# A decoder block on one core: engine programs as one list each, in smaller pieces, and the sorted rows loaded in four transfers

**Profiler page.** One profiled execution on the slowest core, in us unless ns is written; L12 is line 12 of the kernel. 1 busy time (PEld: TensorE's weight loads), 2 busy tenths in 40 slices (PEclk: granted clock), 3 DMA queues, 4 the chain that ended last, 5 costly groups with the idle time before them and its releaser, 6 DMA issues.

```text
span 272.4 us, 3513 instructions
## 1 busy us (share of the span) xinstructions
PE 188.1 (69%) x1066; PEld 122.6 (45%) x1066; DVE 158.8 (58%) x437; ACT 88.2 (32%) x227; POOL 104.3 (38%) x190
## 2 busy tenths in 40 slices
PE   3689999996939795957985068978427057872442
PEld 2277755563516362716874036747214034431221
DVE  1127767979794979581672072062397353599831
ACT  0065444452612452323422023543301014651121
POOL 9740107343550423120443540210433822764533
PEclk9999999999977999799999559999955759998557
DMA  7993051000000000040244700101100200110011
GB/s 199 316 348 128 2 215 56 2 1 0 23 0 0 20 2 19 2 150 6 93 166 167 250 22 0 40 3 37 39 19 0 58 20 0 39 40 0 0 39 39
DMA packets 16273, 17.44 MB, mean 64 GB/s; under 512 B 2928, under 2 KB 13696, under 8 KB 16256
## 3 DMA queue, kind: packets, MB, share of 16 engines
q1 hardware_dynamic: 13328, 14.57, 16.1%
q0 software_dynamic: 768, 2.10, 2.4%
q10 hardware_dynamic: 2160, 0.56, 1.1%
HBM read 7.79 MB, written 5.77 MB: 50 GB/s over the span
## 4 chain that ended last, share of the span: by engine, by line
PE 38%; DVE 30%; issue 10%; DMA 8%; POOL 6%; ACT 4%; SPq 1%; ACTq 1%; POOLq 0%; DVEq 0%
PE bank L1190 16%; PE bank L1248 7%; PE bank L1395 4%; PE bank L1410 4%; DMA w_qk<-in_L_attn_Wk 3%; PE bank L1185 2%; DVE rcos L835 2%; DMA yg<-ys_d,pos 2%; DVE newton L826 2%; DVE newton L825 2%; DMA xs<-xs_d 2%; POOL rstd L361 2%; DVE stats L887 2%; PE bank L1292 2%; POOL yg L407 1%
## 5 line engine op out<-in xcount | busy, mean ns | idle before, releaser
L1248 PE MATMUL bank<-qx,kT 128*128 128x512 f32 x64 | 33.3, 646 | 13.3 <-DVE probs L857 12.0
L1190 PE MATMUL bank<-f_w,oT 128*128 128x512 f32 (+4 forms) x80 | 31.8, 549 | 5.8 <-ACT oT L643 5.8
L358 POOL TENSOR_SCALAR rstd<-agg 128x1 f32<-128x1 f32 x24 | 5.7, 239 | 70.7 <-DVE agg L889 70.3
L572 ACT ACTIVATE qx<-bank,con 32x256 f32<-32x256 f32 x64 | 26.3, 458 | 15.9 <-PE bank L1185 15.3
L1190 PEld LDWEIGHTS bank<-f_w,oT 128*128 128x128 f32 x80 | 16.2, 213 | 19.3 <-issue 8.9
L1248 PEld LDWEIGHTS bank<-qx,kT 128*128 128x128 f32 x64 | 11.8, 197 | 28.7 <-issue 26.4
L344 POOL TENSOR_TENSOR rsin<-qk,rope_tab 128x256 f32<-128x256 f32 x16 | 12.5, 802 | 31.8 <-ACT qk L555 31.7
L857 DVE TENSOR_TENSOR probs<-bank,con 128x512 f32<-128x512 f32 x32 | 21.5, 686 | 5.4 <-PE bank L1248 5.0
L958 DVE TENSOR_TENSOR rsin<-rcos,bank 128x512 f32<-128x512 f32 (+1 forms) x8 | 5.0, 620 | 27.3 <-ACT rcos L620 27.3
L1410 PE MATMUL bank<-slot_w,rsin 128*128 128x256 f32 x56 | 14.9, 409 | 8.2 <-DVE rsin L958 8.2
L1190 PE MATMUL bank<-w_qk,xT 128*128 128x512 f32 x32 | 17.2, 665 | 2.2 <-DMA w_qk<-in_L_attn_Wk 2.2
(11 more groups left out here) (149 smaller groups left out, 410.6 us busy)
## 6 DMA issues: line engine op xcount, KB each, us to landing
slot_w<-ctxT SPq DMA_DIRECT2D x14, 256.0 KB, 2.3
xs_d<-xs SPq DMA_DIRECT2D x2, 896.0 KB, 8.3
xs<-xs_d SPq DMA_DIRECT2D x2, 896.0 KB, 5.3
ys_d<-qkr SPq DMA_DIRECT2D x6, 256.0 KB, 2.2
x_sb<-in_x SPq DMA_DIRECT2D x4, 256.0 KB, 7.6
ctx_sb<-in_ctx SPq DMA_DIRECT2D x1, 1024.0 KB, 11.2
out<-x_sb SPq DMA_DIRECT2D x8, 128.0 KB, 1.7
con<-shape_constants SPq DMA_DIRECT2D x1, 402.5 KB, 3.1
```

The costliest lines, as they stand in the source:

```text
L358: eng.tensor_scalar(rstd[:, n, i:i + 1], agg[:, n, i, 1:2], LN_EPS, None, ALU.add)\
L572: eng.activation(qx[rr, i % 2, :, 2 * r + par, :], two(bank[2][rr, 0:2 * P]), ACT.Copy, scale=con[rr, C_PARITY + par:C_PARITY + par + 1]). ...
L1190: last = eng.matmul(dst, lhsT[:, k, :], w[:, k, :], start=(k == 0), stop=(k == KT - 1))
L1248: eng.matmul(bank[3 + g % 2][:, :], kT[:, i % 2, g // 2, :], qx[:, i % 2, g // 2, 4 * (g % 2):4 * (g % 2) + 4, :].rearrange("p h n -> p (h ...
```

**Old kernel.**

| | before |
|---|---|
| median of three runs | 273.94 us (273.74 to 274.32) |
| profiled execution, its own time | 274.79 us |
| span of that execution's trace | 272.4 us |
| busy in the span | PE 188.1 us (69%), DVE 158.8 (58%), POOL 104.3 (38%), ACT 88.2 (32%) |
| mean granted TensorE clock | 0.876 of full speed |
| chain that ended last, by engine | PE 38%, DVE 30%, issue 10%, DMA 8%, POOL 6%, ACT 4% |
| load of `xs` (896 KB), issue to landing | 5.3 us, twice |
| a 256 KB transfer of the same kind | 2.2 us (`ys_d`), 2.3 us (`slot_w`) |

**Task.**

```python
# 1: linear attention, 16 heads of 16, chunks of 128 tokens, a state carried from chunk 0 to chunk 1
q, k, v = silu(x @ Wq), silu(x @ Wk), x @ Wv          # q, k are then rotated
scores = einsum('bthd,bshd->bhts', qi, ki) * D[None]
o_intra = einsum('bhts,bshd->bthd', scores, vi)
o_inter = einsum('bthd,bhde->bthe', qi * decay_q, S)
xg = (o * sigmoid(x @ Wg1 @ Wg2)) in groups of 16
x = layernorm(x + (xg * rsqrt(mean(xg * xg) + EPS) * weight) @ Wo)
# 2: each token goes through one of 4 experts, chosen by its token id
y = (silu(x @ Wg[e].T) * (x @ Wu[e].T)) @ Wd[e]       # all three are slices of ctx
x = layernorm(x + y)
# 3: along the axis of length 4: a convolution of two steps, projections, a choice of one of 2 slots
#    for each head, causal products of q and k among the 4 steps, their sum over v, a norm, silu gate
x = layernorm(x + (silu(g) * head_norm(o)) @ Wout)
```

**Modification.** Functions are cut smaller: `norm_o` becomes `square_o` and `root_o`; `proj_qkv` becomes `proj_qk` and `proj_v`; `transpose_qk` becomes `turn_q` and `turn_k`; `attend(i)` becomes `attend(i, g)` for each of four groups of heads, each of which now signals `o_made` (waits on it count in fours); `transpose_experts`, the gate projections, the copies of experts, `step_in`, the router weights and the centring of the values are single pieces too. `attention_round` is no longer called: each engine's whole program is one flat list of these pieces in a new order. No arithmetic instruction is added or removed. The load of `xs` becomes four transfers, one for each item, with a semaphore each; for the second half each waits only for its own item of the first. Of the lists only parts are shown.

```diff
@@ -284,9 +284,11 @@
             def load_slots(c):
                 eng.wait_ge(S_(f"scattered{c}"), 16 * L)
-                if c:
-                    eng.wait_ge(S_("xsT_made"), len(ITEMS))
-                eng.dma_start(xs[:, :, :], xs_d[c][:, :].rearrange("(s q) d -> q s d", q=P)).then_inc(S_("xs_in"), 16)
+                for m, (s0, s1) in enumerate(ITEMS):
+                    if c:
+                        eng.wait_ge(S_("xsT_made"), m + 1)
+                    eng.dma_start(xs[:, s0:s1, :], xs_d[c][s0 * P:s1 * P, :].rearrange("(s q) d -> q s d", q=P))\
+                       .then_inc(S_(f"xs_in{c}{m}"), 16)
...
@@ -493,46 +498,85 @@
                     eng.tensor_scalar(shift[:, n:n + 1], agg[:, 2, n, 0:1], rstd[:, 2, n:n + 1], -1.0,
                                       ALU.mult, ALU.mult).then_inc(S_("shift"), 1)
...
+            scatter(1)
+            scale_o(2)
+            ln_rstd(0, 2)
+            scale_o(3)
+            scatter(2)
+            scale_o(4)
+            ln_rstd(0, 3)
+            scatter(3)
+            scale_o(5)
             scale_o(6)
+            ln_rstd(0, 4)
+            scatter(4)
+            ln_rstd(0, 5)
+            scale_o(7)
             scatter(5)
             ln_rstd(0, 6)
-            scale_o(7)
             scatter(6)
             ln_rstd(0, 7)
             scatter(7)
-            for l in range(L):
-                gather(l)
-            for l in range(L):
-                ln_rstd(1, l)
+            gather(0)
+            gather(1)
+            gather(2)
+            gather(3)
+            ln_rstd(1, 0)
+            ln_rstd(1, 1)
+            ln_rstd(1, 2)
+            ln_rstd(1, 3)
             route_weights(0)
             weigh_values(0)
+            gate_values(0)
+            scale_values(0)
+            gather(4)
             route_weights(1)
-            gate_values(0)
+            gather(5)
+            gather(6)
+            gather(7)
+            ln_rstd(1, 4)
             weigh_values(1)
-            scale_values(0)
+            ln_rstd(1, 5)
             gate_values(1)
+            ln_rstd(1, 6)
+            root_of_last(0)
+            ln_rstd(1, 7)
+            route_weights(2)
...
@@ -871,12 +961,16 @@
                 eng.tensor_tensor(heads(og[:, i % 2, :]), heads(bank[1][:, :], 32)[:, :, 0:HD],
                                   heads(gate[:, i, :]), ALU.mult).then_inc(S_("gated"), 1)
-            def norm_o(i):
+            def square_o(i):
                 eng.wait_ge(S_("gated"), i + 1)
                 eng.tensor_tensor(osq[:, i % 2, :], og[:, i % 2, :], og[:, i % 2, :], ALU.mult)\
                    .then_inc(S_("o_squared"), 1)
                 eng.wait_ge(S_("o_squared"), i + 1)
+                if i:
+                    eng.wait_ge(S_("o_rstd"), i)
                 eng.tensor_reduce(oms[:, :], heads(osq[:, i % 2, :]), AX.X, ALU.add).then_inc(S_("o_ms"), 1)
+            def root_o(i):
                 eng.wait_ge(S_("o_ms"), i + 1)
                 if i >= 2:
                     eng.wait_ge(S_("o_normed"), i - 1)
...
@@ -1087,93 +1193,195 @@
                 for l in range(l0, l1):
                     ln_stats(2, L * c + l, x3[:, l, :])
-            def scale1(i):
-                ln_apply(0, i, h1[:, i, :], x1[:, i % 2, :], "h1_done")
...
+            residual1(0)
+            gate_o(1)
+            mask_scores(2, 2)
+            square_o(1)
+            mask_scores(2, 3)
+            copy_kT(3)
+            scale1(0)
+            root_o(1)
+            rope_cos(5)
+            mask_scores(3, 0)
+            rope_add(5)
+            mask_scores(3, 1)
+            decay_state(3)
+            mask_scores(3, 2)
+            copy_kT(4)
+            gate_o(2)
+            square_o(2)
+            mask_scores(3, 3)
+            mask_scores(4, 0)
+            rope_cos(6)
+            residual1(1)
...
+            square_o(6)
+            mask_scores(7, 2)
+            mask_scores(7, 3)
+            root_o(6)
+            residual1(4)
+            gate_o(7)
             activate(0)
+            scale1(4)
             residual1(5)
-            gate_o(6)
-            norm_o(6)
+            square_o(7)
+            root_o(7)
             activate(1)
             scale1(5)
-            gate_o(7)
             residual1(6)
-            norm_o(7)
+            scale1(6)
             activate(2)
-            scale1(6)
-            activate(3)
             residual1(7)
             scale1(7)
+            activate(3)
             residual2(0)
             residual2(1)
             scale2(0)
+            residual2(2)
             conv_step(0)
+            activate(4)
             scale2(1)
-            residual2(2)
+            scale2(2)
             residual2(3)
-            scale2(2)
             scale2(3)
-            activate(4)
             conv_step(1)
             activate(5)
+            pair_weights(0)
             pair_dots(0)
-            pair_weights(0)
-            conv_step(2)
+            activate(6)
             weigh_pairs(0)
             weigh_values(0)
-            activate(6)
+            conv_step(2)
+            activate(7)
             sum_values(0)
-            conv_step(3)
             head_var(0)
             head_rstd(0, 0)
-            activate(7)
+            conv_step(3)
             pair_dots(1)
             pair_weights(1)
+            residual2(4)
             weigh_pairs(1)
             weigh_values(1)
...
+            def proj_qk(i):
                 if i == 0:
-                    eng.wait_ge(S_("xT_copied"), 2)
                     eng.wait_ge(S_("wqk_in"), 32)
                 else:
                     eng.wait_ge(S_("qk_silu"), i)
-                project(bank[0][:, :], xt, w_qk[:, :, :]).then_inc(S_("qk_made"), 1)
+                eng.wait_ge(S_("xT_copied"), max(i, 1) + 1)
+                project(bank[0][:, :], xT[:, :, i * P:(i + 1) * P], w_qk[:, :, :]).then_inc(S_("qk_made"), 1)
+            def proj_v(i):
                 if i == 0:
                     eng.wait_ge(S_("wv_in"), 16)
                 else:
                     eng.wait_ge(S_("v_copied"), i)
                 if i >= 3:
...
@@ -1249,28 +1477,27 @@
                            qx[:, i % 2, g // 2, 4 * (g % 2):4 * (g % 2) + 4, :].rearrange("p h n -> p (h n)"),
                            start=True, stop=True).then_inc(S_("scores_made"), 1)
-            def attend(i):
-                if i:
-                    eng.wait_ge(S_("oT_copied"), i)
-                else:
-                    eng.wait_ge(S_("gate_sig"), TILES)
-                eng.wait_ge(S_("v_copied"), i + 1)
+            def attend(i, g):
+                if g == 0:
+                    if i:
+                        eng.wait_ge(S_("oT_copied"), i)
+                    else:
+                        eng.wait_ge(S_("gate_sig"), TILES)
+                    eng.wait_ge(S_("v_copied"), i + 1)
+                    if i >= L:
+                        eng.wait_ge(S_("state"), KT * (i - L + 1))
+                eng.wait_ge(S_("probs"), 4 * i + g + 1)
                 if i >= L:
-                    eng.wait_ge(S_("state"), KT * (i - L + 1))
-                for g in range(4):
-                    eng.wait_ge(S_("probs"), 4 * i + g + 1)
-                    if i >= L:
-                        for n in range(4):
-                            h = 4 * g + n
-                            eng.matmul(bank[5][32 * n:32 * n + 32, g * P:(g + 1) * P],
-                                       state[:, i - L, h // 8, 32 * (h % 8):32 * (h % 8) + 32],
-                                       qx[:, i % 2, h // 8, h % 8, :], start=True, stop=False)
                     for n in range(4):
                         h = 4 * g + n
-                        last = eng.matmul(bank[5][32 * n:32 * n + 32, g * P:(g + 1) * P], v_sb[:, i % 3, h, :],
-                                          probs[:, i % 2, h, :], start=(i < L), stop=True)
+                        eng.matmul(bank[5][32 * n:32 * n + 32, g * P:(g + 1) * P],
+                                   state[:, i - L, h // 8, 32 * (h % 8):32 * (h % 8) + 32],
+                                   qx[:, i % 2, h // 8, h % 8, :], start=True, stop=False)
+                for n in range(4):
+                    h = 4 * g + n
+                    last = eng.matmul(bank[5][32 * n:32 * n + 32, g * P:(g + 1) * P], v_sb[:, i % 3, h, :],
+                                      probs[:, i % 2, h, :], start=(i < L), stop=True)
                 last.then_inc(S_("o_made"), 1)
...
@@ -1474,65 +1696,198 @@
                     project(bank[4][:, (l - l0) * D:(l - l0 + 1) * D], fT[:, l - l0, :, :], f_out[:, :, :])\
                         .then_inc(S_("fout_made"), 1)
-            for i in range(TILES - 1):
-                attention_round(i)
-            transpose_qk(7)
-            attend(6)
-            for g in range(4):
-                scores(7, g)
+            turn_wg1()
+            transpose_x(0)
+            transpose_x(1)
+            make_wg()
+            proj_v(0)
```

(317 more changed lines are left out.)

348 lines of the change are left out of this document (192 added, 156 removed).

**Effect.** Faster: a run takes 19.1% less time than it did.

The changed kernel takes 222.37 us (220.85 to 222.68, four runs), the kernel before took 274.13 us beside it: a ratio of 0.8089 with a 95% interval of 0.805 to 0.8128, so 51.8 us less.

A forecast was written before the change was run, and what follows sets the result against it. No engine is full; the order in which lists wait for one another bounds the kernel. Terms 9 + 2.5 + 7 + 2 + 1 - 1 + 1 = 21.5 us take 273.9 to about 252.5, put at 254 us, between 244 and 266.

The forecast's parts named there:

- waits that it could not see: Whole kernel: some of the gain lost to unseen waits of the new order, so 254 us instead of about 252.5.
- Both large terms: Attention rounds, 9 us from less slack; second gathers, 7 us from issuing the first one earlier.
- half of the slack of six rounds is 9 us: Attention rounds: PE works ahead during DVE's root steps, saving about 1.5 of 2.8 us slack in each of six.
- the work itself does not shrink: Attention rounds: only slack goes; the work, some 11 us of each 13.8 us round at DVE's share, stays.
- The four loads give 2.5 us.: Load of xs: a quarter lands in about 2.3 us, the whole took 4.92, so PE begins about 2.5 us earlier.
- The second gathers give 7 us: Second gathers, placed right behind group 0's scaling on POOL: issue near 203 instead of 212.46, 7 of 9.5 us counted.
- expert items ahead of the projections 2 more: Expert layer: second expert items pulled ahead of the first projections store their outputs earlier, by perhaps 2 us.
- Start 1 us: Start of the kernel: projecting v and the gate while q and k weights load gives about 1 us.
- router weights take it back: Start of the kernel: moving router weights ahead of the attention costs the 1 us gained there.
- the end 1 us: Last 55 us: the work is a chain through all engines, and the change is worth 1 us.
- Held back by an early piece that waits for late data, 279 us.: Slower case, chance 0.10: early piece delays each of eight rounds by 1.5 us, half the gathers' gain; about 279 us.

**Why the prediction was wrong.**

It forecast 254 us, by a sum of 21.5 us (273.9 less that is 252.4, written as about 252.5) and 1.5 us more for waits that it could not see; measured were 222.4, below its range of 244 to 266. The direction and both places, the attention rounds and the second gathers, were right. Both large terms were too small: the attention rounds by half, and the stage of the second gathers by more than half, mainly because the order of the expert items was counted at 2 us.

**The main cause.** The gain is the order of the lists. With every list put back in its old order, but the finer pieces and the four loads kept, the kernel took 271.2 us beside 275.2 of the kernel before. From there the new order of the attention rounds alone gave 21.8 us (249.4, one run), the new order behind them alone 24.0 us (247.2, one run), and both together reach about 222. Engines that work through their lists in order had kept one another waiting by turns. In the stretch of masked scores the kernel before shows on PE (line, engine, operation, count, busy and mean ns, idle before and what ended it), and on DVE:

```profile
L1248 PE MATMUL bank<-qx,kT 128*128 128x512 f32 x62 | 32.5, 647 | 13.3 <-DVE probs L857 12.0 <-ACT qx L572 1.4
L900 DVE TENSOR_TENSOR x<-bank,x_sb 128x256 f32<-128x256 f32 x5 | 2.1, 424 | 6.6 <-PE bank L1190 6.6
L857 DVE TENSOR_TENSOR probs<-bank,con 128x512 f32<-128x512 f32 x32 | 21.5, 686 | 5.4 <-PE bank L1248 5.0
```

PE stood 12.0 us at the third score of a round, whose bank DVE had not masked, because DVE had its chain of roots and the rotation of another tile ahead of it; then DVE stood 6.6 and 5.0 us for projections and scores that PE had not been able to start. The changed kernel has the same groups as:

```profile
L1476 PE MATMUL bank<-qx,kT 128*128 128x512 f32 x62 | 31.8, 608 | 0.0
L999 DVE TENSOR_TENSOR x<-bank,x_sb 128x256 f32<-128x256 f32 x4 | 1.7, 418 | 0.2 <-PE bank L1398 0.2
L947 DVE TENSOR_TENSOR probs<-bank,con 128x512 f32<-128x512 f32 x32 | 21.8, 686 | 3.4 <-PE bank L1476 3.2
```

**"A round takes 13.8 us, 11 of them DVE's work and 2.8 slack; half of the slack of six rounds is 9 us; the work itself does not shrink."** Wrong size: 20.3 us. Half of DVE's slack was a fair guess: DVE's idle time in the stretch fell from 18.4 to 8.3 us (the length less the busy time), 10.1 us. The step that failed is the last one. DVE's busy time there fell from 70.26 to 60.11 us, 10.2 us that the sum had put at nothing. (Seen from PE, the same 20.3 us are 15.0 of idle time, all that it had, and 5.3 of busy time.)

The rows of both traces split the 10.2 us into two parts of about 5 us. One is count. The router weights and one half of the centring now run before the first scores, when DVE had nothing to do: nine of these instructions (3.7 us) lie in the stretch before, and two (1.0 us) after, so seven instructions of 2.7 us went. With all nine put back into the rounds the stretch grew by 2.9 us and the kernel took about 2.5 us more. The rotation of one tile and the layer norm of one tile also lie outside the stretch now, and the head norm of one more tile lies inside. The other part is the same instructions in less time: the multiply by the cosine table took 978 ns on average before and 745 after, the first and the third instruction of a root step 230 and 294 ns before and 175 after, while the second went from 237 to 267. The timeline of before shows how they grow: DVE's root instructions of 0.17 to 0.18 us take 0.64 while GpSimd runs its sine part.

```profile
76.64 1.39 POOL L344 TENSOR_TENSOR rsin<-qk,rope_tab 128x256 f32<-128x256 f32 x2
...
76.74 0.64 DVE L826 TENSOR_TENSOR newton<-newton,ors 128x16 f32<-128x16 f32 x1
77.42 0.64 DVE L827 SCALAR_TENSOR_TENSOR ors<-newton,ors 128x16 f32<-128x16 f32 x1
78.09 0.18 DVE L825 SCALAR_TENSOR_TENSOR newton<-newton,ors 128x16 f32<-128x16 f32 x1
```

The Trainium skill, SBUF — State Buffer, section "Who interferes with whom", says that a DVE instruction with two inputs in SBUF and a GpSimd instruction that reads SBUF exclude one another, and that which one waits goes by which began first. These rows agree: the two inputs are in SBUF, GpSimd's first instruction began 0.1 us ahead of DVE's, and 0.64 us is close to one GpSimd instruction of about 0.7 (1.39 for two). That all of the 5 us of shorter instructions is such overlap is not shown: no run changed the overlap by itself.

**"The four loads give 2.5 us."** About right in size. The old order with four loads and finer pieces gave 4.0 us in all, and 5.0 in the stage that holds the loads (34.2 us before, 29.2). The landing itself was taken too short: the first 256 KB of `xs` landed after 2.96 us there, not 2.3, so 2.0 us and not 2.6 less than the 4.92 of the whole. A part that the forecast did not have came on top: the first gather was issued 1.5 us ahead of the second loads and landed in 2.7 us, where before it was issued beside the 896 KB and took 5.25. In the new order the same stage takes 31.0 us, so a little of this is lost again.

**"The second gathers give 7 us, expert items ahead of the projections 2 more."** 9 us were counted where the stage gave 24.1. The gathers' own gap (12 us between the last store and the first gather) was read correctly. The failed step is the 2 us: the time until the last store was not examined. From the first row sum to that store the kernel before took 44.3 us, the changed one 27.1. In the list of before the last two expert items stood behind other work that waited itself:

```profile
187.26 0.69 DVE L958 TENSOR_TENSOR rsin<-rcos,bank 128x512 f32<-128x512 f32 x1 [4.91 <-ACT rcos L620]
187.87 0.69 DVE L1059 TENSOR_REDUCE w_qk<-probs 128x256 f32<-128x512 f32 x1
...
194.50 0.69 DVE L1066 TENSOR_REDUCE fvar<-ctx_sb 128x32 f32<-128x512 f32 x1 [5.42 <-ACT ctx_sb L671]
...
197.57 0.41 DVE L958 TENSOR_TENSOR rsin<-rcos,bank 128x256 f32<-128x256 f32 x1
198.03 1.93 PE L1410 MATMUL bank<-slot_w,rsin 128*128 128x256 f32 x4 [4.51 <-DVE rsin L958]
```

DVE stood 4.9 us for item 6, which PE reached only after a projection step, with the sum of group 0 behind it; the squares that need the sum came late, so DVE stood 5.4 us for them, with item 7 behind them, though ACT had the silu of item 7 ready at 193.94. With this interleave alone put back the kernel took 16.6 us more than the changed one, and with the gathers alone put back 14.7 us more. The traces of four kernels that all have the new attention give the two parts by the length of this stage, from the first row sum to the first one after the second gathers:

| | gathers late | gathers early |
|---|---|---|
| expert items in the old interleave | 60.4 us | 51.3 us |
| expert items early | 49.9 us | 35.1 us |

(In the kernel of 60.4 us the rest of the lists behind the attention is in the old order too, and what that costs in this stage is in the numbers below.) So the early gathers alone are worth 9.1 us, where 7 had been counted, the early items alone 10.5, where 2 had been counted, and both together 25.3, which is 5.7 more than their sum. Rows that wait for the later of two things gain less when only one of them is early. Adding the gaps of the trace of before, as the forecast did, could not show these 5.7 us.

**"Start 1 us, router weights take it back, the end 1 us."** The start was right: the first masked scores come 0.5 us earlier, with more done by then (DVE 18.75 us busy in 33.40 against 13.85 in 33.90). The end was too small: 5.3 us. With the old interleave of the expert items alone put back, the stage to the end took 55.2 us, against 51.8 in the changed kernel and 57.1 before, so 3.4 of the 5.3 us hang on that interleave, far ahead of the end; what gave the others is open.

**"Held back by an early piece that waits for late data, 279 us."** Did not occur. DVE begins the router weights at 24.12, right behind its own work, and no wait for the weights is seen.

**The clock.** The prediction left it out. In the attention the granted clock was 0.94 of full speed before and 1.00 after, over the whole execution 0.876 and 0.924. Before, PE stood idle for 4.3 us until 80.78, and from 78.8 to 85.5 the granted clock was 0.50, the 1.2 GHz level. The chain of before shows the same four scores at the lower level and, a round later, at the full one:

```profile
80.78 3.75 PE bank L1248 x4
...
94.99 1.96 PE bank L1248 x4
```

Score matmuls of 128x512 took 647 ns on average before and 608 after, 2.4 us over 62, and other matmuls of the stretch, such as those of the output projection (414 ns before, 379 after), shortened too. Over the whole execution PE's busy time for the same 1066 matmuls fell from 188.1 to 176.8 us. So the clock is a part of the gain that comes with the waits being gone, and the 2.4 us of the score matmuls are not all of it. How much of the 11.3 us is the clock, and how much of it lies on the chain, is not separated.

What stays open: what the finer pieces are worth inside the new order, since no kernel here has whole rounds of scores and weighted values in the new order; what of the attention's gain is the shorter DVE instructions; and how much the clock gives on the chain.

**What to carry to other kernels.**

Busy shares of 69% and 58% on in-order lists are not a limit. Take the two engines that end each other's waits and ask of each how much of its time in the stage is idle; do not add the two idle times, since both shrink by the same microseconds. Here PE's 15.0 us of idle time in the attention all went, and its busy time fell by 5.3 us as well. Ask also whether the work itself shrinks: instructions may leave the tight stage, run with less overlap of another engine, or, on PE, at a higher granted clock. On DVE shorter work made up half of the stage's gain here. When something is issued too late, look also at what it waits for: here either of two late things moved alone gave 9.1 or 10.5 us, and both together 25.3. Work with no dependence on the tight stage is worth about its own length if it moves to where its engine has nothing to do: here 2.7 us went, and putting them back cost 2.9 us in the stage and about 2.5 in all.

**What was not expected of the hardware.**

The same root instruction of DVE on 128x16 took 0.17 us alone and 0.64 beside GpSimd's sine part; in the changed kernel a single one of them took 1.82 us at 59.10, across two such GpSimd instructions (59.48, 1.41 us for both). In that row DVE's record begins 0.38 us ahead of GpSimd's, so it does not show which of the two began first. A chain of short DVE instructions is thus a dear place for such an overlap: one link grew to ten times its length.

The first gather of rows on GpSimd's queue took 5.25 us when a load of 896 KB was issued 0.34 us behind it. With the lists in the old order and the load in four transfers, the first gather was issued 1.5 us ahead of them and took 2.7, but the third, issued among them, took 5.17. The second gathers, with no such load beside them, took 2.7 to 2.9 before. As far as these rows show, the first gather was helped by its lead over the load; that the load is in four parts did not spare the gathers beside it.
